# A four-layer block on one core: another top-16 search, another way to weigh heads, one head's sums on VectorE, and another order of work

### What is the reference?

```python
x = x + attention_A(layernorm(x), ctx)     # 16 heads of 8, rope, softmax over 128 keys
x = x + experts_B(layernorm(x))
x = x + attention_C(layernorm(x), ctx)     # head h sees every 1st, 2nd, 4th or 8th key
x = x + quantised_D(layernorm(x))          # rounds to +-127, multiplies, scales back

def experts_B(x):                          # 8 heads, 32 keys on each side, top 16
    sim = einsum("bthpd,hkpd->pbthk", q, keys)
    s1, i1 = top_k(sim[0], 16)
    s2, i2 = top_k(sim[1], 16)
    all_scores = s1[..., :, None] + s2[..., None, :]          # 256 pairs
    final_scores, pk = top_k(all_scores, 16)
    hidden = gelu(x_norm . expert_down[idx]) * relu(final_scores)
    return hidden . expert_up[idx]                            # 1024 experts
```

### Which lines change?

- Top 16: eight maxima are taken of each row of 32 similarities, once. Candidates by head are now 94: all 32 first similarities plus the largest second one, the 32 second ones (the largest eight replaced by a low value) plus the largest first one, and blocks of the largest eight of both. `top_second` is gone; `top_rest` runs on half the rows.
- Layer A's four groups of scores have a bank each, and its weights, outputs and the other stages sit in other banks.
- Layer A's heads are weighed with the values (128 x 32, padded) as the loaded operand, four heads into four column groups; ScalarE copies the result, and TensorE transposes it back.
- Three inverse roots are one GpSimd instruction; the rescaling of D is regrouped (ScalarE scales, VectorE adds the residual at the end, the product is in f32 and not bf16), and layer C's second set of values comes from smaller matmuls without a copy of strided rows.
- The pair sums of head 5 are made by VectorE, in place.
- Weights are prepared ahead of the loop, the loop has 40 steps, and every engine's order is new.

```diff
-PAIRS = [(0, 1, 16), (1, 1, 8), (2, 1, 5), (3, 1, 4), (4, 1, 3), (5, 3, 2), (8, 8, 1)]
-NCAND = sum(a * b for _, a, b in PAIRS)
+BLOCKS = [(0, 2, 7), (2, 2, 4), (4, 4, 2)]
+NCAND = 2 * NKEY + sum(a * b for _, a, b in BLOCKS)
...
+HERE = (5,)
+THERE = tuple(h for h in range(EH) if h not in HERE)
...
+        scores_a_at = (SC[:, 0:512], SC[:, 512:1024], PT[:, :], M1[:, :])
...
-        STEPS = TILES + 6
+        STEPS = TILES + 8
...
-                    last = pe.matmul(heads_a_at[:, h * VW:(h + 1) * VW], a_pt[:, g, j * P:(j + 1) * P], a_v[:, t % 2, h, :],
-                                     start=True, stop=True)
+                    last = pe.matmul(heads_a_at[32 * j:32 * j + 32, g * P:(g + 1) * P], a_v[:, t % 2, h, :],
+                                     a_pt[:, g, j * P:(j + 1) * P], start=True, stop=True)
...
+            def heads_back_a(t, by=None):
...
+                for g in range(GROUPS):
+                    last = pe.transpose(back_a_at[:, g * P:(g + 1) * P], a_ht[:, g * P:(g + 1) * P], ident)
+                last.then_inc(S["a_back"], 1)
...
             def top_rest(t):
                 dve.wait_ge(S["b_t1"], t + 1)
-                for i in range(2 * EH):
-                    last = dve.match_replace(b_rest[:, i, :], b_top[:, i, 0:8], b_sim[:, t % 2, i, :], LOW)
+                for h in range(EH):
+                    last = dve.match_replace(b_rest[:, h, :], b_top[:, 2 * h + 1, 0:8], b_sim[:, t % 2, 2 * h + 1, :], LOW)
                 last.then_inc(S["b_t2"], 1)
-
-            def top_second(t):
-                dve.wait_ge(S["b_t2"], t + 1)
-                for i in range(2 * EH):
-                    last = dve.max(b_top[:, i, 8:16], b_rest[:, i, :])
-                last.then_inc(S["b_t3"], 1)
...
+            def pair_sums_here(t, h):
+                dve.wait_ge(S["b_sim_ready"], t + 1)
+                place_of_weights(t, h)
+                dve.tensor_tensor(
+                    b_w[:, h % NW, :].rearrange("p (i j) -> p i j", j=NKEY),
+                    b_sim[:, t % 2, 2 * h, :].unsqueeze(2).to_broadcast([P, NKEY, NKEY]),
+                    b_sim[:, t % 2, 2 * h + 1, :].unsqueeze(1).to_broadcast([P, NKEY, NKEY]),
+                    ALU.add).then_inc(S["b_here_ready"], 1)
```

More of the change, by code:

```diff
@@ L75, in sofar, with freed @@
         return min(max(t + 1, 0), TILES)
-    def freed(eng, *users):
+    def freed(eng, by, *users):
+        if by is not None:
+            if by:
+                eng.wait_ge(S[by[0]], by[1])
+            return
         for signal, per, nth, t in users:
@@ new lines, in build @@
+        rows_b_at, sim_at, ffn_at = M0[:, 0:P], M0[:, :], PT[:, 0:P]
+        rows_c_at, queries_c_at, keys_c_at, values_c_at = M0[:, 0:P], M0[:, 0:P], M0[:, 0:P], PT[:, 0:P // 2]
+        weights_c_at, heads_c_at = (B0, M1), B0[:, 0:HEADS * VW]
+        out_rows_c_at, out_c_at = B0[:, 0:P], B0[:, 0:P]
+        rows_d_at, product_d_at = M0[:, 0:P], M1[:, 0:P]
+        names = """first_loaded keys_loaded rest_loaded first_tr first_ready tr_done tr_copied sim_done sim_ready rhs_tr rhs_done
+        columns_ready bo_done bias_ready rq_ready rq_done rhs_ready setup_pool
@@ L294, in turn @@
                 wait(pe, S["tr_copied"], r - 1)
+                if r == 6:
+                    pe.wait_ge(S["sim_ready"], 1)
                 for j in range(n):
@@ L341, in values_a, with scores @@
                 pe.matmul(values_a_at, xct[:, t % NXCT, P:2 * P], wt[:, WV0, :], start=True, stop=True).then_inc(S["a_vproj"], 1)
[L343 to L350, removed]
+            def scores(t, by=(None, None, None)):
+                pe.wait_ge(S["a_kbd_ready"], t + 1)
+                freed(pe, by[0], ("c_exp", 2, 2, t - 4), ("a_exp", GROUPS, 2, t - 1))
+                freed(pe, by[1], ("c_v_ready", 1, 1, t - 2), ("x2_ready", 1, 1, t - 3), ("a_ptcopy", GROUPS, 3, t - 1),
+                      ("a_exp", GROUPS, 3, t - 1))
+                freed(pe, by[2], ("d_out_ready", 1, 1, t - 7), ("a_rope_ready", 1, 1, t))
+                for g in range(GROUPS):
+                    pe.matmul(scores_a_at[g], a_qkt[32 * g:32 * g + 32, t % 2, 0:P],
@@ L376, in weigh, with output_rows_a @@
                 last.then_inc(S["a_pv"], 1)
-            def output_rows_a(t):
+            def heads_back_a(t, by=None):
+                pe.wait_ge(S["a_ht_ready"], t + 1)
+                freed(pe, by, ("a_ht_ready", 1, 1, t))
+                for g in range(GROUPS):
+                    last = pe.transpose(back_a_at[:, g * P:(g + 1) * P], a_ht[:, g * P:(g + 1) * P], ident)
+                last.then_inc(S["a_back"], 1)
+            def output_rows_a(t, by=None):
                 pe.wait_ge(S["a_o_ready"], t + 1)
-                freed(pe, ("a_o_ready", 1, 1, t))
+                freed(pe, by, ("c_ptcopy", 2, 1, t - 3), ("x3_ready", 1, 1, t - 4), ("a_ptcopy", GROUPS, 2, t))
@@ L400, in hidden @@
                 pe.wait_ge(S["b_xst_ready"], t + 1)
+                if t == 0:
+                    pe.wait_ge(S["tr_copied"], 7)
+                    pe.wait_ge(S["bias_ready"], 1)
+                    pe.wait_ge(S["rhs_ready"], 1)
                 wait(pe, S["b_cg_ready"], 2 * t - 1 + half)
@@ L448, in scores_c, with values_c @@
-            def scores_c(t):
+            def values_c(t, by=None):
+                pe.wait_ge(S["xct_ready"], t + 1)
+                if t == 0:
+                    pe.wait_ge(S["tr_copied"], 8)
+                freed(pe, by, ("x2_ready", 1, 1, t - 1), ("a_ptcopy", GROUPS, 3, t + 1), ("a_exp", GROUPS, 3, t + 1),
+                      ("c_v_ready", 1, 1, t - 1))
+                by_stride = wt[:, WV1, :].rearrange("p (g c d) -> p c g d", c=GROUP, d=DK)
+                for c, (p0, n) in enumerate(((0, P), (0, 64), (64, 32), (96, 32))):
+                    o = 0 if c == 0 else GROUPS * DK
+                    last = pe.matmul(values_c_at[p0:p0 + n, o:o + GROUPS * DK], xct[:, t % NXCT, P:P + n],
+                                     by_stride[:, c, :, :], start=True, stop=True)
+                last.then_inc(S["c_vproj"], 1)
@@ L503, in product_d @@
                 pe.matmul(product_d_at, d_yqt[:, t % 2, :], rhs_q[:, :], start=True, stop=True).then_inc(S["d_int"], 1)
-            for s in range(STEPS):
-                at(s - 6, rows_d)
+            turn(0)
+            turn(1)
+            turn(2)
+            turn(3)
+            turn(4)
+            key_weights()
+            turn(5)
+            turn(6)
+            turn(7)
+            turn_rhs()
+            output_bias()
+            turn_rhs_back()
+            for s in range(STEPS):
+                at(s - 5, queries_c)
+                at(s - 6, output_rows_c)
+                at(s - 4, experts, 5)
+                at(s - 2, weights, 0)
+                at(s - 5, scores_c)
+                at(s - 2, weights, 1)
+                at(s - 4, experts, 6)
+                at(s - 2, weights, 2)
+                at(s - 6, output_c)
+                at(s - 2, weigh, 0)
+                at(s - 4, experts, 7, (0,))
+                at(s - 2, weigh, 1)
+                at(s - 2, weights, 3)
+                at(s - 4, experts, 7, (1,))
+                at(s - 2, weigh, 2)
+                at(s - 2, weigh, 3)
+                at(s - 5, weights_c, 0)
+                at(s - 2, heads_back_a)
+                at(s - 4, feed_forward)
+                at(s - 2, output_rows_a)
+                at(s - 3, hidden, 0)
+                at(s - 2, output_a)
+                at(s - 3, hidden, 1)
+                at(s - 8, rows_d)
+                at(s - 5, weights_c, 1)
+                at(s - 3, values_c)
+                at(s - 5, weigh_c, 0)
+                at(s - 3, experts, 0, (0,))
+                at(s - 3, experts, 0, (1,))
@@ L517, in _ @@
                 at(s - 3, experts, 2)
-                at(s - 4, weights_c, 0)
-                at(s - 3, values_c)
-                at(s - 3, keys_c)
+                at(s - 1, values_a)
+                at(s - 2, keys_c)
+                at(s - 1, scores)
                 at(s - 3, experts, 3)
-                at(s - 4, weights_c, 1)
-                at(s - 1, scores, 0)
-                if s == 1:
-                    turn(4)
-                    turn(5)
-                at(s - 1, values_a)
@@ L612, in exps @@
                     h = GROUP * g + j
-                    sc = (g % 2) * 512 + j * P
-                    last = act.activation(a_p[:, g, j * P:(j + 1) * P], SC[:, sc:sc + P], ACT.Exp,
+                    last = act.activation(a_p[:, g, j * P:(j + 1) * P], scores_a_at[g][:, j * P:(j + 1) * P], ACT.Exp,
                                           bias=a_nmax[:, t % 2, h:h + 1])
@@ L621, in take_weights, with take_heads_a @@
                 copy(a_pt[:, g, :], weights_a_at[g][:, :]).then_inc(S["a_ptcopy"], 1)
+            def take_heads_a(t):
+                act.wait_ge(S["a_pv"], GROUPS * t + GROUPS)
+                wait(act, S["a_back"], t)
+                copy(a_ht[:, :], heads_a_at[:, :]).then_inc(S["a_ht_ready"], 1)
```

(140 more changed lines are left out.)

523 lines of the change are left out of this document (215 added, 308 removed).

### Where does the old version spend its time?

How to read it: one execution, slowest core, us unless ns; L and a number is a source line. 1 busy time by engine, 2 the same in 40 slices (tenths; PEclk the granted TensorE clock), 3 DMA queues, 4 the chain that set the end, 5 groups by cost and what they waited for, 6 DMA issues and landing times.

```text
span 1050.1 us, 24568 instructions
## 1 busy us (share of the span) xinstructions
PE 963.7 (92%) x7049; PEld 797.8 (76%) x7049; DVE 946.0 (90%) x4669; ACT 714.1 (68%) x2306; POOL 779.8 (74%) x655
## 2 busy tenths in 40 slices
PE   5778999999999999999999999999999999999884
PEld 3756778787887787878877878788778787887673
DVE  3259999999999999999999999999999999999983
ACT  2246777777778777777777777777867777778543
POOL 0047777888888878888878888888878888878841
PEclk9559999999999999999999999999999999999995
DMA  5000000000000000000000000000000000000000
GB/s 145 1 6 6 7 7 7 9 6 4 10 9 9 10 8 10 9 2 9 9 9 9 9 9 9 3 9 9 10 8 9 10 8 3 8 2 4 4 3 10
DMA packets 20405, 11.21 MB, mean 11 GB/s; under 512 B 3889, under 2 KB 20017, under 8 KB 20145
## 3 DMA queue, kind: packets, MB, share of 16 engines
q1 hardware_dynamic: 20272, 9.65, 3.3%
HBM read 7.54 MB, written 2.10 MB: 9 GB/s over the span
## 4 chain that ended last, share of the span: by engine, by line
DVE 42%; PE 32%; issue 12%; POOL 8%; ACT 5%; SPq 1%; DMA 1%; DVEq 0%; POOLq 0%; ACTq 0%
DVE b_w L1029 12%; PE PT L374 8%; DVE b_rest L988 7%; PE M L422 5%; DVE b_top L982 5%; DVE b_top L994 4%; POOL ab_r L778 4%; PE M L364 4%; PE SC L350 4%; PE H L412 3%; DVE a_nmax L936 3%; ACT a_p L614 3%; POOL b_sum L801 2%; DVE c_nmax L1067 2%; PE B L364 2%
## 5 line engine op out<-in xcount | busy, mean ns | idle before, releaser
L801 POOL TENSOR_TENSOR b_sum<-b_sim 128x1024 f32<-128x1024 f32 x256 | 483.7, 1910 | 51.5 <-DVE b_w L1029 51.5
L1029 DVE SCALAR_TENSOR_TENSOR b_w<-b_sum,b_thr 128x1024 f32<-128x1024 f32 x256 | 336.6, 1318 | 5.1 <-PE H L412 2.0
L412 PE MATMUL H<-const,b_w 128*128 128x128 f32 x2048 | 282.3, 277 | 3.4 <-DVE b_w L1029 3.0
L412 PEld LDWEIGHTS H<-const,b_w 128*128 128x128 f32 x2048 | 240.5, 146 | 5.0 <-DVE b_w L1029 3.6
L614 ACT ACTIVATE a_p<-SC,a_nmax 128x128 f32<-128x128 f32 x512 | 143.1, 385 | 39.9 <-DVE a_nmax L936 39.7
L374 PEld LDWEIGHTS PT<-a_v,a_pt 128*128 128x128 f32 x1024 | 130.9, 200 | 3.5 <-DVE rhs_row L907 1.0
L374 PE MATMUL PT<-a_v,a_pt 128*128 128x9 f32 x1024 | 132.0, 256 | 0.6 <-DVE rhs_row L907 0.6
L778 POOL TENSOR_TENSOR ab_r<-ab_var,neghalf 128x2 f32<-128x2 f32 (+1 forms) x33 | 53.1, 1609 | 104.2 <-DVE ab_var L970 97.2
L824 POOL TENSOR_TENSOR b_cand<-b_top 128x64 f32<-128x64 f32 (+5 forms) x224 | 120.0, 569 | 3.7 <-DVE b_top L994 3.7
L698 ACT ACTIVATE c_p<-SC,c_nmax 128x128 f32<-128x128 f32 (+3 forms) x512 | 111.3, 360 | 1.9 <-DVE c_nmax L1067 1.9
L576 ACT ACTIVATE a_pt<-M 128x512 f32<-128x512 f32 x96 | 57.9, 603 | 54.2 <-PE M L364 54.2
(11 more groups left out here) (161 smaller groups left out, 1978.1 us busy)
## 6 DMA issues: line engine op xcount, KB each, us to landing
a_x<-in_x_dram SPq DMA_DIRECT2D x32, 64.0 KB, 2.0
out_dram<-d_out SPq DMA_DIRECT2D x32, 64.0 KB, 1.8
a_ctx<-in_ctx_dram SPq DMA_DIRECT2D x64, 8.0 KB, 1.7
a_ctx<-in_ctx_dram SPq DMA_DIRECT2D x32, 32.0 KB, 2.0
raw<-in_L_ffn_wq_dram SPq DMA_DIRECT2D x1, 1024.0 KB, 5.3
a_ctx<-in_ctx_dram SPq DMA_DIRECT2D x32, 16.0 KB, 1.8
raw<-n_L_ffn_expert_down_dram SPq DMA_DIRECT2D x1, 512.0 KB, 6.7
up_sb<-in_L_ffn_expert_up_dram SPq DMA_DIRECT2D x1, 512.0 KB, 5.7
```

Of the source, the lines that this page charges most:

```text
L412: last = pe.matmul(H[:, c * P:(c + 1) * P], b_w[:, h % NW, c * P:(c + 1) * P], ident, start=(h == 0 and c % 4 == 0), stop=(h == EH - 1), i ...
L801: pool.tensor_tensor(b_sum[:, h % NS, :].rearrange("p (i j) -> p i j", j=NKEY), b_sim[:, t % 2, 2 * h, :].unsqueeze(2).to_broadcast([P, NK ...
L1029: dve.scalar_tensor_tensor(b_w[:, h % NW, :], b_sum[:, h % NS, :], b_thr[:, t % 2, h:h + 1], b_sum[:, h % NS, :], ALU.is_ge, ALU.mult).the ...
```

### How fast was the old version?

| | before |
|---|---|
| time, median of 3 runs | 1051.83 us (1051.1 to 1057.05) |
| profiled execution: time, span | 1051.88 us, 1050.1 us |
| TensorE matmul, weight load busy | 963.7 us (92%), 797.8 us (76%) |
| VectorE busy | 946.0 us (90%) |
| ScalarE, GpSimd busy | 714.1 us (68%), 779.8 us (74%) |
| chain that ended last | DVE 42%, PE 32%, issue 12%, POOL 8%, ACT 5% |
| mean granted TensorE clock | 0.954 |

### What was expected?

The prediction took VectorE to bound the steady part. Saving 6 to 16 us of its work and 13 us of its idle time, with start and end unchanged, gave 1027 us, between 1000 and 1053.

### What happened to the run time?

Faster: a run takes 1.1% less time than it did.

| | before | after |
|---|---|---|
| median of 11 runs | 1056.32 us (1048.22 to 1057.99) | 1043.07 us (1039.26 to 1048.19) |
| ratio, 95% interval | | 0.989 (0.9863 to 0.9918) |
| profiled execution: time, span | 1051.88 us, 1050.1 us | 1045.81 us, 1044.0 us |
| chain that ended last | DVE 42%, PE 32%, POOL 8% | DVE 41%, POOL 39%, PE 9% |

The account below looks back on a forecast made before the run.

Parts of the forecast that it names:

- net price of VectorE's own work: On VectorE, second maximum and half the replacements go, wider passes and one head's sums come: net saving 0.2 to 0.5 us a tile.
- less idle time of VectorE: In VectorE's steady part, lighter work on other engines can only shorten its 0.9 us idle a tile: 0.4 us, 13 us.
- Start and end: Before and after the steady part, VectorE idles about 75 us; taken as unchanged, setup delaying the first tile but emptying the first step.
- about 4 were forecast: GpSimd's load of 25 us falls to about 21, losing one 1.9 us sum in eight, one root and the final addition.
- strongest counter-case: In front of VectorE, the new order puts fresh waits of 1 us a tile, work unchanged: 1075 us; slower had chance 0.15.

### Why the direction held and the size did not

Right was the direction. VectorE is the busiest engine after the change (573.39 of the 600 us from 300 to 900 us, TensorE 545.13); before it, TensorE was level with it (578.73 and 577.49 us). The net price of VectorE's own work was near: 6 to 16 us were to be saved, and its busy time fell by 18.2 us (946.0 to 927.8). The second maximum and half of the replacements went (51 and 41 us in all), the wider passes over 94 candidates cost 35 us more, the sums of one head 39 us.

The size was wrong: 27 us were forecast, 13 measured. Two terms of the sum failed.

1. The 13 us that were to come from less idle time of VectorE, 0.4 us a tile. The argument was that whatever gets lighter on GpSimd, TensorE and ScalarE "can only shorten" that idle time. It grew instead, from 0.8 to 1.3 us a tile at full granted clock. Over the whole run a tile (the distance from one tile's threshold to the next) took 29.93 us before and 29.47 us after. The new order sends each tile's variances to GpSimd for one merged root and takes the result up at once, 25.1 us of waiting in all, where the order before had other work between. That wait is not a loss that can simply be taken back: with one masking pass put in front of it the kernel took 1056 us and not 1043, and the time stood before other instructions behind TensorE.

2. Start and end, which were left as they are, took about 4 us more each in the profiled executions. That the weights are prepared ahead of the loop, and that the last tile has a longer way behind it, are the likely reasons.

The deeper error is that every instruction was priced by its own row on its own engine. VectorE's masking (the pass that keeps the sums above the threshold) reads two operands from SBUF, eight times 1.28 us a tile, and GpSimd reads SBUF for its 1.9 us sums; the two exclude each other, and the later one waits for most of what is left of the other. That is the main cause of the small outcome, and of the idle time that did not shrink: it costs the changed kernel about 0.5 us a tile, 16 us in 32 tiles. With a one-operand pass of as many elements in place of the masking (mask and product left out) the changed kernel took 1003 us and not 1043, and a tile at full granted clock 28.40 us and not 29.43. Of these 1.03 us, some 0.55 are the replacement's own, as each of eight passes is 0.07 us shorter; the rest is the exclusion. The kernel before gained 0.52 us a tile by the same replacement (29.70 to 29.18), no more than the shorter pass. So at full granted clock the change takes 0.27 us off a tile with the exclusion and 0.78 us without it, and without it VectorE's idle time did not grow (1.05 to 1.0 us a tile). The whole time of the kernel before, 1051 us with either pass, hides its gain, because 18 of its 31 steps then ran at a mean granted clock of 0.94, with 30.7 us a tile; why the clock fell is open. One reservation stays: TensorE, busy 97% of that kernel's time, may have held its gain down, and then a part of the 0.78 us comes of TensorE's lighter program in the changed kernel.

The exclusion also says what the parts were worth. Moving the sums of one head to VectorE is neutral: with all of them on GpSimd the kernel took 1040 us, within the uncertainty of 1043, as the 39 us of sums that left VectorE came back in its masking (344.5 to 382.2 us), in passes of 2.55 us and the like, about one in each tile. GpSimd's root of 1.5 us was mostly such a wait, 0.55 us with the one-operand pass; merging roots took 95 us off the roots (143.9 to 48.5), but 72 us of it came back in the sums (1910 to 2233 ns each) and 29 us in the rotation (730 to 1640 ns). GpSimd's busy time fell by 64 us (779.8 to 715.9), 2 us a tile, which is one sum, where about 4 were forecast.

And there is a second bound, which the forecast did not price: TensorE in the kernel before. The new search alone took 57 us of passes off VectorE there and made the kernel 5% slower, 1107 us: in most tiles a masking now met a sum and took about 3 us, and VectorE waited for scores and for the last product. With the one-operand pass the same kernel took 1034 us, but a tile at full granted clock took 29.29 us, no less than the 29.18 us of the kernel before with that pass, though VectorE had 1.7 us less to do in it (26.4 and 28.1 us busy). TensorE was busy 98% and 97% of these stretches, so its program, and not VectorE's, set the step there. The 17 us between 1034 and 1051 are for the most part the granted clock (7 steps at 0.94 against 18). The whole change with the one-operand pass stands at 28.40 us a tile and 1003 us, with TensorE busy 93%: the rest of the change, beside the search, is worth some 30 us where the exclusion is out of the way. Which part of it lifts TensorE's bound, the new weighing or another, is not shown, as no run has them apart.

The strongest counter-case, fresh waits of 1 us a tile before VectorE with unchanged work, was half there: a fresh wait of 0.8 us a tile came, and less work paid for it.

### What carries over to other kernels?

Before pricing a move between VectorE and GpSimd, look at the spread of durations of one instruction: a median of 1.28 us with a maximum near 3 us, or a sum of 1.9 us with some of 3.0, is a sign that two-operand passes and GpSimd's instructions block each other, and the timeline tells whether they do. Where they do, work moved from one engine to the other can buy little, as here. Work that VectorE saves in passes that do not block is worth its time only if the order still keeps the blocking ones apart and no other engine sets the step, so lay out the order around those pairs first. A wait at the head of a busy engine is no reserve until a run without it shows that nothing else takes its place. And before a replacement is said to bring nothing, compare its tiles at the same granted clock.

### What was not expected of the hardware?

- A two-operand VectorE pass and a GpSimd instruction do not share: 1.27 us alone against 2.55 us behind a running sum, and a sum of 1.91 us against 3.02 us behind a running pass. In the kernel before, GpSimd's busy time holds 146 us of this (779.8 against 633.5 us with the one-operand pass). Without it a tile there took 29.18 us at full granted clock and not 29.70, no more of a gain than the shorter pass makes.
- Taking 57 us of passes off the busiest engine made the kernel 54 us slower (1106.79 against 1053.33 us), the order being the same; at full granted clock a tile took 31.0 us against 29.7.
- The same kernel ran at two steps: with the one-operand pass in the kernel before, a tile took 29.18 us at full granted clock and 30.71 us at a mean of 0.94, TensorE being busy 97% of both stretches. What lowered the clock is open.
